# Macaron block on eight cores: the down weights transposed at each load instead of once ahead, the weight scales reduced through DRAM, and the three weights taken in another order

## What was changed

Three things. (1) scr_d is no longer transposed ahead: down loads dslab with a transposing DMA straight from scr_d. (2) The order of the weights is Wg, Wu, Wd, so that the two relayouts that remain run under the quantization of the next weight. (3) The loads for the means are issued by ScalarE on a queue of their own, and scale_of sums over partitions by a store of 128 values to DRAM, a load as one row and an activation with accumulation, and broadcasts by a store and a load, where two pairs of matmuls did both.

```diff
-        wlist = [(2, wd_in, scr_d, scr_dT, C, II),
-                 (0, wg_in, scr_g, scr_gT, II, C),
-                 (1, wu_in, scr_u, scr_uT, II, C)]
+        qm = DmaQ(nc, ctx, "qm", nc.scalar, k=4)
+        wlist = [(0, wg_in, scr_g, scr_gT, II, C, True),
+                 (1, wu_in, scr_u, scr_uT, II, C, True),
+                 (2, wd_in, scr_d, scr_dT, C, II, False)]
...
         def mean_batch(oi, win, RR, CC2, nb):
...
-                nc.sync.wait_ge(S.sem, mb_guard[b])
-            tok = qtern.put(ap2(mbat[b], 0, BN),
-                            win[nb * BW_ * P:(nb + 1) * BW_ * P, :])
-            qtern.wait(S, tok)
+                nc.scalar.wait_ge(S.sem, mb_guard[b])
+            tok = qm.put(ap2(mbat[b], 0, BN),
+                         win[nb * BW_ * P:(nb + 1) * BW_ * P, :])
+            qm.wait(S, tok)
...
         def scale_of(oi, widx, RR, CC2):
...
-            TE.inc(nc.tensor.matmul(psum(7, 1, 1), acc[:], onescol[:],
-                                    start=True, stop=True))
-            S.wait(TE)
-            S.inc(nc.scalar.activation(sca[:1, 0:1], psum(7, 1, 1), ACT.Copy,
+            t1 = qso.put(bass.AP(scr_red.tensor, 0, [[1, P], [1, 1]]), acc[:])
+            sc_prev["t1"] = t1
+            qso.wait(nc.scalar, t1)
+            t2 = qm.put(rowbuf[0:1, :],
+                        bass.AP(scr_red.tensor, 0, [[P, 1], [1, P]]))
+            sc_prev["t2"] = t2
+            qm.wait(S, t2)
...
+            S.inc(nc.scalar.activation(ap2(obat, 0, P, 1), rowbuf[0:1, :],
+                                       ACT.Copy, accum_out=sca[0:1, 0:1],
                                        scale=1.0 / float(RR * CC2)))
...
-            TE.inc(nc.tensor.matmul(psum(7, 2), onesrow[:], sca[:1, 0:2],
-                                    start=True, stop=True))
-            scale_guard[0] = TE.c
-            V.wait(TE)
-            V.inc(nc.vector.tensor_copy(wsc[:, 2 * widx:2 * widx + 2],
-                                        psum(7, 2)))
-            V.wait(V)
+            t3 = qso.put(bass.AP(scr_sca.tensor, 0, [[2, 1], [1, 2]]),
+                         sca[0:1, 0:2])
+            sc_prev["t3"] = t3
+            qso.wait(nc.scalar, t3)
+            t4 = qm.put(wsc[:, 2 * widx:2 * widx + 2],
+                        bass.AP(scr_sca.tensor, 0, [[0, P], [1, 2]]), slow=True)
+            qm.wait(V, t4)
+            qm.wait(S, t4)
...
-            qso.wait_all(nc.sync)
-            relayout_pend = [
-                (lambda sn=scr_nat, st=scr_T, rr=RR, cb_=cb:
-                 relayout_block(sn, st, rr, cb_))
-                for cb in range(CC2 // P)]
-
-        for em in relayout_pend:
-            em()
+            if do_rl:
+                qso.wait_all(nc.sync)
+                relayout_pend = [
+                    (lambda sn=scr_nat, st=scr_T, rr=RR, cb_=cb:
+                     relayout_block(sn, st, rr, cb_))
+                    for cb in range(CC2 // P)]
+        while relayout_pend:
+            relayout_pend.pop(0)()
...
-                    tds = qtern.put(dslab[hb][:], scr_dT[ic * P:(ic + 1) * P, :])
+                    tds = qtern.put(dslab[hb][:], scr_d[:, ic * P:(ic + 1) * P],
+                                    transpose=True)
```

More of the change, by code:

```diff
@@ L217, in build_nc @@
         red = sbt0("red", [P, 24])
+        rowbuf = sbt0("rowbuf", [1, P])
         sca = sbt0("sca", [1, 2])
@@ L220, in build_nc @@
         qg = DmaQ(nc, ctx, "qg", nc.sync, k=4)
-        ALLQ.append(qg)
-        wlist = [(2, wd_in, scr_d, scr_dT, C, II),
-                 (0, wg_in, scr_g, scr_gT, II, C),
-                 (1, wu_in, scr_u, scr_uT, II, C)]
+        qm = DmaQ(nc, ctx, "qm", nc.scalar, k=4)
+        ALLQ.extend([qg, qm])
+        scr_red = nc.dram_tensor("scr_red", [P], F32, kind="Internal").ap()
+        scr_sca = nc.dram_tensor("scr_sca", [2], F32, kind="Internal").ap()
+        wlist = [(0, wg_in, scr_g, scr_gT, II, C, True),
+                 (1, wu_in, scr_u, scr_uT, II, C, True),
+                 (2, wd_in, scr_d, scr_dT, C, II, False)]
         def nbat(RR, CC2):
@@ L229, in build_nc @@
         mean_sdone = {}
-        scale_guard = [0]
         mb_guard = [0, 0]
@@ L234, in build_nc @@
         bb_guard = [None, None]
+        sc_prev = {"t1": None, "t2": None, "t3": None}
         def mean_batch(oi, win, RR, CC2, nb):
@@ L255, in scale_of @@
             V.wait(S, mean_sdone[oi][NB - 1])
-            V.wait(TE, scale_guard[0])
+            if sc_prev["t1"] is not None:
+                qso.wait(V, sc_prev["t1"])
             V.inc(nc.vector.tensor_reduce(acc[:], red[:, 8 * oi:8 * oi + NB],
@@ L259, in scale_of @@
             V.wait(V)
-            TE.wait(V)
-            TE.inc(nc.tensor.matmul(psum(7, 1, 1), acc[:], onescol[:],
-                                    start=True, stop=True))
-            S.wait(TE)
-            S.inc(nc.scalar.activation(sca[:1, 0:1], psum(7, 1, 1), ACT.Copy,
+            nc.scalar.wait_ge(V.sem, V.c)
+            if sc_prev["t2"] is not None:
+                qm.wait(nc.scalar, sc_prev["t2"])
+            t1 = qso.put(bass.AP(scr_red.tensor, 0, [[1, P], [1, 1]]), acc[:])
[5 more added lines that the diff above has]
+            qm.wait(S, t2)
+            if sc_prev["t3"] is not None:
+                qso.wait(S, sc_prev["t3"])
+            S.wait(S)
+            S.inc(nc.scalar.activation(ap2(obat, 0, P, 1), rowbuf[0:1, :],
+                                       ACT.Copy, accum_out=sca[0:1, 0:1],
                                        scale=1.0 / float(RR * CC2)))
@@ L270, in scale_of @@
             V.wait(V)
-            TE.wait(V)
-            TE.inc(nc.tensor.matmul(psum(7, 2), onesrow[:], sca[:1, 0:2],
-                                    start=True, stop=True))
-            scale_guard[0] = TE.c
-            V.wait(TE)
-            V.inc(nc.vector.tensor_copy(wsc[:, 2 * widx:2 * widx + 2],
-                                        psum(7, 2)))
-            V.wait(V)
+            nc.scalar.wait_ge(V.sem, V.c)
+            t3 = qso.put(bass.AP(scr_sca.tensor, 0, [[2, 1], [1, 2]]),
[6 more added lines that the diff above has]
+            qm.wait(S, t4)
+        prev_tr = [None, None]
         relayout_pend = []
-        prev_tr = [None, None]
         def relayout_block(scr_nat, scr_T, RR, cb):
@@ L291, in relayout_block @@
                                  ap2(trow[b], 0, RR))
-        for oi, (widx, win, scr_nat, scr_T, RR, CC2) in enumerate(wlist):
+        for oi, (widx, win, scr_nat, scr_T, RR, CC2, do_rl) in enumerate(wlist):
             NB = nbat(RR, CC2)
@@ L298, in build_nc @@
             nxt0 = wlist[oi + 1] if oi + 1 < len(wlist) else None
+            NBn = nbat(nxt0[4], nxt0[5]) if nxt0 is not None else 0
             scale_of(oi, widx, RR, CC2)
@@ L302, in build_nc @@
             BN = BW_ * CC2
-            NBn = nbat(nxt0[4], nxt0[5]) if nxt0 is not None else 0
             vdone = {}
```

## The computation

```python
def _weight_quant(w):
    scale = 1.0 / jnp.clip(jnp.mean(jnp.abs(w)), 1e-05)
    return jnp.clip(jnp.round(w * scale), -1.0, 1.0) / scale
def _act_quant(x):
    scale = 127.0 / jnp.clip(jnp.max(jnp.abs(x), axis=-1, keepdims=True), 1e-05)
    return jnp.clip(jnp.round(x * scale), -128.0, 127.0) / scale
def _bitlinear(x, w):
    return jnp.einsum('bsi,oi->bso', _act_quant(x), _weight_quant(w))
def ffn(x):              # w_gate, w_up [4096, 1024]; w_down [1024, 4096]
    return _bitlinear(silu(_bitlinear(x, w_gate)) * _bitlinear(x, w_up), w_down)

x = x + 0.5 * ffn(layernorm(x))
x = x + attn(layernorm(x))
x = x + 0.5 * ffn(layernorm(x))
```

## Where the time went without the edit

| | |
|---|---|
| time, median of 3 | 8705.61 us (8688.18 to 8706.99) |
| profiled execution | 8683.96 us, span of its slowest core 8682.4 us |
| cores' spans | 8598.1 to 8682.4 us, granted clock 0.804 to 0.811 |
| busy | PE 3575.4 us (41%), DVE 2658.7 (31%), ACT 1356.6 (16%), POOL 680.0 (8%) |
| chain that ended last | PE 32%, DVE 24%, DMA 20%, SyncE's queue 10%, ACT 9%, issue 5% |
| DMA | 842.26 MB, 1009166 packets, of them 638992 under 512 B |

### One profiled run, no edit

One profiled execution on the slowest core, in us unless ns is written; L12 is line 12 of the kernel. 1 busy time (PEld: TensorE's weight loads), 2 busy tenths in 40 slices (PEclk: granted clock), 3 DMA queues, 4 the chain that ended last, 5 costly groups with the idle time before them and its releaser, 6 DMA issues.

```text
span 8682.4 us, 50232 instructions; the slowest of 8 cores (8598.1 to 8682.4 us)
## 1 busy us (share of the span) xinstructions
PE 3575.4 (41%) x15884; PEld 1590.8 (18%) x15884; DVE 2658.7 (31%) x2722; ACT 1356.6 (16%) x1961; POOL 680.0 (8%) x572
## 2 busy tenths in 40 slices
PE   0002464335353554334363545343363535343463
PEld 0000121222121221221121212221121212131121
DVE  1231302671321202572312112473302132374302
ACT  2321110222010200222010201121110201121110
POOL 0000110001010100001010101001010101000110
PEclk9999798668787888667797888767797878776797
DMA  9895243302324243302323242402233232401243
GB/s 229 270 279 140 80 118 86 56 0 87 102 83 126 78 116 92 73 0 80 84 92 119 90 118 90 85 0 68 81 103 116 87 109 90 102 1 58 79 115 97
DMA packets 1009166, 842.26 MB, mean 97 GB/s; under 512 B 638992, under 2 KB 901136, under 8 KB 989200
## 3 DMA queue, kind: packets, MB, share of 16 engines
q1 hardware_dynamic: 974224, 671.27, 29.3%
q10 hardware_dynamic: 25344, 117.45, 3.5%
q0 software_dynamic: 9344, 50.34, 2.1%
HBM read 536.89 MB, written 167.77 MB: 81 GB/s over the span
## 4 chain that ended last, share of the span: by engine, by line
PE 32%; DVE 24%; DMA 20%; SPq 10%; ACT 9%; issue 5%; DVEq 0%; ACTq 0%; POOL 0%; POOLq 0%
PE psA L532 11%; PE psA L539 10%; DMA dslab<-scr_dT 9%; SPq L60 8%; PE psA L634 7%; DVE s2v L573 3%; ACT gate_w L548 3%; DMA scr_hq<-hqb 3%; ACT u_w L551 3%; PE psA L798 2%; DVE hqi L601 2%; DVE hqb L604 2%; DMA trow<-scr_d 1%; DVE xkb L771 1%; DVE oh L879 1%
## 5 line engine op out<-in xcount | busy, mean ns | idle before, releaser
L634 PE MATMUL psA<-dslab,hqT 128*128 128x512 bf16 x4096 | 1103.7, 424 | 1937.2 <-DMA dslab<-scr_dT 1936.5
L532 PE MATMUL psA<-gslab,xqT 128*128 128x512 bf16 x4096 | 999.7, 388 | 1472.4 <-DMA uslab<-scr_uT 818.7
L557 POOL TENSOR_TENSOR hbuf<-gate_w,u_w 128x512 f16<-128x512 f32 x512 | 648.0, 1266 | 6548.5 <-ACT u_w L551 6548.5
L539 PE MATMUL psA<-uslab,xqT 128*128 128x512 bf16 x4096 | 973.2, 381 | 0.0
L634 PEld LDWEIGHTS psA<-dslab,hqT 128*128 128x128 bf16 x4096 | 407.0, 106 | 2632.5 <-issue 2338.0
L532 PEld LDWEIGHTS psA<-gslab,xqT 128*128 128x128 bf16 x4096 | 378.4, 99 | 2069.0 <-issue 1693.6
L573 DVE TENSOR_REDUCE s2v<-hbuf 128x4 f32<-128x16384 f16 x16 | 275.5, 17216 | 1273.4 <-POOL hbuf L557 1273.4
L646 DVE SCALAR_TENSOR_TENSOR xres<-psA,dsc,xres 128x1024 f32<-128x1024 f32 x64 | 77.8, 1278 | 1917.8 <-PE psA L634 1917.8
L548 ACT ACTIVATE gate_w<-psA,gsc 128x512 f32<-128x512 f32 x512 | 352.9, 689 | 1754.8 <-PE psA L539 1754.6
L539 PEld LDWEIGHTS psA<-uslab,xqT 128*128 128x128 bf16 x4096 | 403.4, 98 | 492.5 <-issue 16.6
L398 DVE TENSOR_SCALAR lnv<-lnv 128x4 f32<-128x4 f32 x24 | 4.1, 171 | 1405.8 <-ACT xqb L388 1405.8
(11 more groups left out here) (213 smaller groups left out, 3266.9 us busy)
## 6 DMA issues: line engine op xcount, KB each, us to landing
gslab<-scr_gT SPq DMA_DIRECT2D x128, 1024.0 KB, 5.5
uslab<-scr_uT SPq DMA_DIRECT2D x128, 1024.0 KB, 8.0
dslab<-scr_dT SPq DMA_DIRECT2D x512, 256.0 KB, 3.0
scr_hq<-hqb ACTq DMA_DIRECT2D x64, 1024.0 KB, 3.9
xres<-x SPq DMA_DIRECT2D x4, 4096.0 KB, 13.2
mbat<-Wd SPq DMA_DIRECT2D x8, 2048.0 KB, 10.2
wbat<-Wd SPq DMA_DIRECT2D x8, 2048.0 KB, 31.2
mbat<-Wg SPq DMA_DIRECT2D x8, 2048.0 KB, 25.0
```

The costliest lines, as they stand in the source:

```text
L532: inst = nc.tensor.matmul(psum(bk_g, IW), ap2(xqT[alt], ct * TTILE + sub * P, P), ap2(gslab[sb_], ct * IW, IW), start=(ct == 0), stop=(ct ...
L539: inst = nc.tensor.matmul(psum(bk_u, IW), ap2(xqT[alt], ct * TTILE + sub * P, P), ap2(uslab[sb_], ct * IW, IW), start=(ct == 0), stop=(ct ...
L557: G.inc(nc.gpsimd.tensor_mul(ap2(hbuf, sub * II + iw * IW, IW), gate_w[sb_][:], u_w[sb_][:]))
L634: inst = nc.tensor.matmul(psum(sub * NCW + cw, CW), ap2(hqT[hb], sub * P, P), ap2(dslab[hb], cw * CW, CW), start=(ic == 0), stop=(ic == NI ...
```

## A guess before measuring

The prediction took the down loop as bound by load latency and the prologue as DMA-bound up to its tail: +307 us and -75 us make +232, plus 40 for collisions and clock, giving 8980 us, range 8830 to 9220.

## Timing with the edit

The kernel now needs 3.9% more time.

The changed kernel takes 9041.69 us (median of 10, 9000.64 to 9093.78) where the kernel before, run beside it, takes 8694.5 us (8669.61 to 8735.65): ratio 1.0394, 95% interval 1.0366 to 1.0423. It is slower by about 340 us; the forecast was 8980 us in a range of 8830 to 9220. The profiled execution's slowest core is core 3, with a span of 9012.9 us.

A forecast was written before the change was run, and what follows sets the result against it.

The forecast's parts named there:

- Mechanism of the down stages: Down projection loop: bound by load latency with two buffers in flight, one turn of two steps taking 6.25 us, not by TensorE.
- Its size: Down stages: 0.9 to 1.6 us more per dslab landing, about 0.6 us per step, 512 x 0.6 = +307 us.
- collisions and clock: Down stages: 40 us added for colliding transposes and for the clock, on top of the +232 us sum.
- The clock: Down stages: TensorE will idle longer in each step, granted clock already 0.89; priced within the 40 us shared with collisions.
- The saving in the prologue: First 753 us: scr_d's transposes and stores go, scr_u's relayout moves under the quantization of Wd; 90 us saved.
- The scales through DRAM: Prologue: three scales now make four small DMA trips each in a row, costing about 15 us.

## Afterwards

### Why the prediction was right, and where only its sum was

**The outcome.** The change made the kernel about 340 us slower (ratio 1.0394). The main cause is the transposing load of the down weights, made 512 times: put alone into the old kernel it costs 229 us (8908.42 against 8679.65 us). The rest is the prologue, the preparation of the three weights. There the new order of the weights and the dropped relayout save 102 us (8806 us with these two and the transposing load), but the loads for the weights' means, moved to ScalarE, and the scales sent through DRAM cost 216 us together. 229 - 102 + 216 = 343.

**Mechanism of the down stages: right.** The forecast said that two buffered steps share one turn of load latency and matmuls, so that half of each microsecond of landing is paid per step. A third buffer in the old kernel gave back 530 us (8661 to 8131 us), and a third buffer with transposing loads about 526 us (to 8349 us), although those landed later still (3.9 us). A loop held by DMA throughput would not have moved so.

**Its size: too large.** The forecast took 0.9 to 1.6 us more per landing, from weight transposes of the same shape that lie queued behind each other (median 4.6 us), and added 40 us for collisions and clock, 347 us in all, where the transposing load alone cost 229 us. Measured landings grew by 0.5 us in the median (3.0 to 3.5 us). The DMA share was 0.83 while the weight transposes that the forecast used were issued (1514 to 1527 us of the kernel before), and it is 0.49 in the first down stage, where a transfer of the same shape lands sooner; that waiting behind neighbours makes the difference is the likely reading, which no run shows. The sum of the 16 stages grew by 211 us on core 3, the slowest, 0.41 us per step. Of that the chain that ended last puts 127 us on landings and 55 us on SyncE's issues. The forecast read the longer issue (1.15 to 1.33 us) and gave it no term.

**The clock: small, and in that sum.** On core 3 the granted clock over the down stages averages 0.88 after against 0.92 before, between the levels of 1.2 and 2.4 GHz, and the profile's busy time of their matmuls goes from 1078.7 to 1157.5 us. TensorE idles longer in these stages, as forecast: it waits 2091.2 us for dslab where it waited 1941.2 us. About half of the groups of matmuls run beside the other buffer's load, so only 19 of the 79 us stand in the chain that ended last. How much of them is the clock's alone no run separates.

**A transpose and a plain load.** The Trainium skill's page "Advanced Engine Details and Errata", section "X-Bar Transpose (TRN2)", says that transposing DMAs are as fast as regular ones. By it the change would have been nearly free in the down stages. This case's traces disagree for 256 KB: 3.5 against 3.0 us to landing and 1.22 against 0.51 us to issue.

**The saving in the prologue: right in kind, a little small.** The forecast gave 90 us for the missing relayout and the tail hidden under the last quantization. With mean loads and scales left as they were, the prologue ends at 643 us and not 754 us on core 3, and the kernel is 102 us faster (8806 us) than with the transposing load alone (8908 us).

**The scales through DRAM: the mis-sized term.** The forecast's 15 us for three scales had no row behind it. Even the first scale, on DMA engines with a share of 0.01, lasts 17.5 us. The second runs beside 1 MB relayout transposes and 2 MB weight loads and lasts 50 us, with trips of 12, 8, 6 and 21 us. Put in alone, beside mean loads issued ahead, the scales cost 94 us; taken out of the changed kernel alone, they gave back 90 us.

**The mean loads: the step that was left out.** The forecast did not price their move from SyncE to ScalarE at all. In the old kernel SyncE issues these loads ahead of the work; in the changed one ScalarE issues a load behind its own activations and waits for it in the next line of the program, so the second buffer is of no use. ScalarE's waits for these loads are 376.1 us against 40.5 us when SyncE issues them, and the DMA share falls to 0.61 at 217 GB/s in the quantization of Wg, which otherwise runs at 0.94 and 316 GB/s. Alone the move costs 126 us. Whether ScalarE could issue each load one batch earlier, and so keep the prefetch, was not tried.

So the time came within 62 us of the forecast (9041.69 against 8980) by the luck of two errors that cancel for the most part: the down stages were priced 118 us too dear (347 against 229) and the prologue 189 us too cheap (-75 forecast, 216 - 102 = +114 measured).

### What to carry to other kernels

Price each term of a change from a row in the state in which it will run: a landing from a full queue is too high for a loop with idle DMA engines, and a small transfer that looks free can take up to 28 us when megabyte transfers are queued around it. Moving a load's issue into the stream of an engine that also computes, right ahead of its use, ends its prefetch, however many buffers it has. In a two-deep loop about half of each 0.1 us of landing is paid in every step, so look for a third buffer before arguing about the load's form.

### What the runs showed of the hardware that was not expected

- Odd and even cores part under the transposing loads: in the changed kernel cores 1, 3, 5, 7 have spans of 8977.3 to 9012.9 us and cores 0, 2, 4, 6 of 8834.7 to 8871.4 us; before, all lie within 8598.1 to 8682.4 us, without that pattern. The sum of the down stages is 1965 to 1971 us on the odd cores and 1850 to 1883 us on the even ones, with median dslab landings of 3.5 to 3.6 us against 3.3 to 3.4 us. The clock parts with them: over the down stages 0.87 to 0.88 is granted on the odd cores and 0.91 to 0.92 on the even ones. Of the 118 us between cores 3 and 2, landings are 72 us and matmuls 61 us in the chain that ended last (893 against 821, 634 against 573), and the rest goes the other way. With three buffers the spans no longer part (8289.4 to 8344.1 us). Why odd cores land later, and whether the clock follows from it, stays open.
- A store of 128 values took 27.93 us to land behind queued loads, and the four small trips in a row took 17.5 us even in the first scale of the changed kernel, where the DMA share was 0.01.
- One issue of a 4096 x 128 relayout transpose of Wg held SyncE's queue for 24.7 us in the median beside other traffic (13.0 to 54.9 us).
